# Moving the gathers for the last block's maxima from the AND blocks into the NOT half blocks

## The diff under test

The maxima of the last batch block are taken in the NOT phase. Each of the first three NOT blocks looks at its own 32 tiles and at 4 tiles of the last batch block (fields 0 to 3 of one row tile), so that a half block has 18 instead of 16; their indices are copied into `seen_ahead`. The last NOT block's first half looks at the remaining 20. In it the late gathers, maxima, the reduction over partitions and the second computing of scales leave the AND blocks, which become one loop; the last block's scale is known and used in the last NOT half block, where the reduction over partitions for X_PREV now comes.

```diff
@@ -97,17 +97,18 @@
 SEEN = F * RT
+SEEN_AHEAD = F // 2
+SEEN_BLOCK = SEEN + SEEN_AHEAD
+SEEN_HALF = SEEN_BLOCK // NOTS
+SEEN_LAST = SEEN - (BLOCKS - 1) * SEEN_AHEAD
+LAST_TILE = TILES - RT
 SEEN_RING = 3
-SEEN_IN = [len(range(q, SEEN, SEEN_RING)) for q in range(SEEN_RING)]
 SEEN_FIRST = [(0,), (1, 2), (3,), (4, 5), (6,), (7,), (8,), ()]
-SEEN_SECOND = [(), (), (), (9,), (10, 11), (12,), (13, 14), (15,)]
+SEEN_SECOND = [(), (), (9,), (10, 11), (12,), (13, 14), (15,), (16, 17)]
+LAST_SECOND = [(), (), (9,), (10, 11), (12, 13), (14, 15), (16, 17), (18, 19)]
 TAKE_AT = 5
 FIRST_AT = (1, 2, 3, 5)
 SECOND_AT = (1, 2, 3, 4)
-LATE = SEEN // NOTS
-LATE_BLOCKS = 2
-LATE_EACH = LATE // LATE_BLOCKS
-LATE_ASK, LATE_KNOWN = 15, 15
 PARTS = F + NOTS
...
@@ -177,10 +178,10 @@
         stage = sb("stage", [P, 2, RT, COLS], i32)
-        late_idx = sb("late_idx", [P, RT // NOTS, F], i32)
+        seen_ahead = sb("seen_ahead", [P, SEEN_AHEAD], i32)
         part_max = sb("part_max", [P, 14])
         all_max = sb("all_max", [P, 14])
-        piece = sb("piece", [P, 16])
+        piece = sb("piece", [P, SEEN_LAST + 1])
         up = sb("up", [P, 12])
...
@@ -506,6 +505,16 @@
                                           reduce_op=MAX).then_inc(max_known, 1)
+            def seen_row(n, last):
+
+                if last:
+                    t, f = (0, n) if n < F else (1 + (n - F) // SEEN_AHEAD, SEEN_AHEAD + (n - F) % SEEN_AHEAD)
+                elif n < SEEN:
+                    t, f = n // F, n % F
+                else:
+                    return seen_ahead[:, n - SEEN:n - SEEN + 1]
+                return stage[:, 0, t, C_ALL + f:C_ALL + f + 1]
+
             hold(idx_ready, 1)
...
@@ -520,24 +529,23 @@
                     hold(not_in[t], i * (16 * NOTS) + 32)
-                hold(seen_done, i * SEEN + 1)
+                hold(seen_done, i * SEEN_BLOCK + 1)
                 pool.tensor_copy(stage[:, 0, :, :], idx[:, bass.ds(i * RT, RT), :]).then_inc(staged, 1)
                 pool.tensor_copy(stage[:, 1, :, :], idx[:, bass.ds(i * RT + RT, RT), :]).then_inc(staged, 1)
-                if last:
-                    pool.tensor_copy(late_idx[:, :, :], idx[:, TILES - RT // NOTS:TILES, C_ALL:C_ALL + F]).then_inc(staged, 1)
-                hold(staged, i * 2 + (3 if last else 2))
+                if not last:
+                    pool.tensor_copy(seen_ahead[:, :], idx[:, bass.ds(i + (LAST_TILE + 1), 1), C_ALL:C_ALL + SEEN_AHEAD]
+                                     .rearrange("p t f -> p (t f)")).then_inc(staged, 1)
+                hold(staged, i * 3 + (2 if last else 3))
                 for j in range(NOTS):
                     asked = 5 + 3 * j
                     final = last and j == 1
                     def look(k):
-                        n = j * (SEEN // NOTS) + k
-                        t, f = n // F, n % F
-                        hold(seen_done, i * SEEN + max(n - 1, 1))
+                        n = j * SEEN_HALF + k
+                        hold(seen_done, i * SEEN_BLOCK + max(n - 1, 1))
                         if n == 2:
                             hold(third_clear, 1)
-                        gather(seen[n % SEEN_RING], table, ALL_ROWS - 1,
-                               stage[:, 0, t, C_ALL + f:C_ALL + f + 1]).then_inc(seen_in[n % SEEN_RING], 16)
+                        gather(seen[n % SEEN_RING], table, ALL_ROWS - 1, seen_row(n, last)).then_inc(seen_in[n % SEEN_RING], 16)
                     def next_rows(t):
...
@@ -556,13 +564,14 @@
                         over_partitions(X_JOB, 1, asked + 1, i, 3 * NOTS)
+                        over_partitions(X_PREV, 1, asked + 2, i, 3 * NOTS)
                         for t in range(1, RT):
...
                             first_fresh(t)
-                        over_partitions(X_JOB + 1, 1, asked + 2, i, 3 * NOTS)
+                        over_partitions(X_JOB + 1, 1, asked + 3, i, 3 * NOTS)
                         continue
...
@@ -592,7 +601,7 @@
                             at += 1
-                    for k in range(at, SEEN // NOTS):
+                    for k in range(at, SEEN_LAST if last else SEEN_HALF):
                         look(k)
...
@@ -617,20 +626,12 @@
                        stage[:, 0, t, C_REM + f:C_REM + f + 1]).then_inc(part_in[p % 2], 16)
-            def look_late(n):
-                if n >= 2:
-                    hold(late_done, n - 1)
-                if n == LATE_EACH:
-                    hold(and_out, 32)
-                gather(acc_rows[:, n % 2, :], table, ALL_ROWS - 1,
-                       late_idx[:, n // F, n % F:n % F + 1]).then_inc(late_in[n % 2], 16)
-
-            def and_block(i, late=False):
+            with pool.Fori(0, BLOCKS) as i:
                 hold(taken, i * R_AND + R0_AND)
                 hold(part_done, i * PARTS_BLOCK + 1)
                 pool.tensor_copy(stage[:, 0, :, :], idx[:, bass.ds(i * RT, RT), :]).then_inc(staged, 1)
                 pool.tensor_copy(stage[:, 1, :, :], idx[:, bass.ds(i * RT + RT, RT), :]).then_inc(staged, 1)
-                hold(staged, i * 2 + (2 * BLOCKS + 3))
+                hold(staged, i * 2 + (3 * BLOCKS + 1))
                 def place(n):
...
@@ -654,15 +655,6 @@
                         add_part(i, p)
-                    if late and k % 2 == 0 and k // 2 < LATE_EACH:
-                        look_late(i * LATE_EACH + k // 2)
-                    if late and i == LATE_BLOCKS - 1 and k == LATE_ASK:
-                        over_partitions(X_PREV, 1, 5 + 3 * NOTS * BLOCKS)
-
-            for n in range(LATE_BLOCKS):
-                and_block(n, late=True)
-            with pool.Fori(LATE_BLOCKS, BLOCKS) as i:
-                and_block(i)
             used = BLOCKS * TILES_AND // ROWS
...
@@ -1021,8 +1013,6 @@
             with act.Fori(0, BLOCKS) as i:
-                after(late_scaled, i + 1)
-
                 def split_row(r):
...
@@ -1047,7 +1037,6 @@
                         last.then_inc(act_freed, 1)
-                after(late_done, i * LATE_EACH + LATE_EACH)
                 act.wait_ge(and_out, i * 16 + 16)
...
@@ -1394,13 +1382,12 @@
                 V.tensor_tensor(Hb[:, 1, m, :], tmp[:, m % 2, :], Hb[:, 0, m, :], ALU.subtract).then_inc(h_split, 1)
-            def see(i, n):
+            def see(i, n, last=False):
                 q = n % SEEN_RING
-                dve.wait_ge(seen_in[q], i * (16 * SEEN_IN[q]) + 16 * (n // SEEN_RING + 1))
-                largest(col(piece, n % (SEEN // NOTS)) if n % (SEEN // NOTS) < 15 else col(field_run, 1),
-                        seen[q]).then_inc(seen_done, 1)
+                dve.wait_ge(seen_in[q], i * (16 * SEEN_BLOCK // SEEN_RING) + 16 * (n // SEEN_RING + 1))
+                largest(col(piece, n if last else n % SEEN_HALF), seen[q]).then_inc(seen_done, 1)
             def part(i, p):
...
@@ -1479,13 +1469,16 @@
                         for k in () if final else SEEN_FIRST[m]:
-                            see(i, j * (SEEN // NOTS) + k)
+                            see(i, j * SEEN_HALF + k, last)
                         if m == 1:
                             job_max(2 * j)
                         if m == 2:
                             job_scale(2 * j)
+                        if m == 1 and final:
+                            ask_for(1)
                         if m == RT and final:
-                            step(V.memset(col(x_max, BLOCKS), 1.0))
+                            known(1)
+                            step(V.tensor_copy(col(x_max, BLOCKS), col(all_max, X_PREV)))
                             step(V.tensor_copy(col(x_max, BLOCKS + 1), col(x_max, 1)))
...
@@ -1516,8 +1509,8 @@
                                 take_next(RT - 1)
-                            for k in () if final else SEEN_SECOND[n]:
-                                see(i, j * (SEEN // NOTS) + k)
+                            for k in () if final else (LAST_SECOND if last else SEEN_SECOND)[n]:
+                                see(i, j * SEEN_HALF + k, last)
                             if final and n in SECOND_AT:
...
@@ -1536,13 +1527,17 @@
                         continue
-                    dve.wait_ge(seen_done, i * SEEN + (1 + (j + 1) * (SEEN // NOTS)))
-                    step(V.tensor_reduce(col(field_run, 0), piece[:, 0:SEEN // NOTS - 1], AX.X, ALU.max), si, per)
-                    step(V.tensor_tensor(col(field_run, 0), col(field_run, 0), col(field_run, 1), ALU.max), si, per)
+                    dve.wait_ge(seen_done, i * SEEN_BLOCK + (1 + (SEEN_LAST if last else (j + 1) * SEEN_HALF)))
+                    here = SEEN_LAST if last else SEEN_HALF - j * SEEN_AHEAD
+                    step(V.tensor_reduce(col(field_run, 0), piece[:, 0:here], AX.X, ALU.max), si, per)
+                    if last:
+                        step(V.tensor_tensor(col(field_run, 0), col(field_run, 0), col(field_run, 1), ALU.max), si, per)
                     if j == 0:
```

(80 more changed lines are left out.)

## What the kernel has to compute

```python
e = stack([tbl_f[ids[:, f]] for f in range(8)], axis=1)             # 2048 x 8 x 1024
x_not = take(e, not_idx, axis=1)                                    # two fields
t = tanh(relu(x_not @ Wn1 + bn1) @ Wn2 + bn2)
iv = e.at[:, not_idx, :].set(t)

def pair_fuse(pairs, W1, b1, W2, b2):
    v = concatenate([take(iv, pairs[:, 0], axis=1), take(iv, pairs[:, 1], axis=1)], axis=-1)
    return relu(v @ W1 + b1) @ W2 + b2

and_out = pair_fuse(and_pairs, Wa1, ba1, Wa2, ba2)                  # two pairs
or_out = pair_fuse(or_pairs, Wo1, bo1, Wo2, bo2)                    # one pair
z = (and_out.sum(axis=1) + or_out.sum(axis=1) + einsum('bfh,f->bh', iv, remaining)) / count
h = maximum(concatenate([z, dense_ctx], axis=1) @ W_top1 + b_top1, 0.0)
y = maximum(h @ W_top2 + b_top2, 0.0) @ W_top3
```

## The kernel as it stood

| | before |
|---|---|
| median of 3 runs | 2104.41 us (2094.72 to 2112.14) |
| profiled execution, time | 2104.11 us |
| its span | 2102.3 us |
| TensorE (PE) busy | 2068.1 us, 98% |
| weight loads (PEld) | 928.7 us, 44% |
| VectorE (DVE) busy | 1025.9 us, 49% |
| ScalarE (ACT) busy | 535.3 us, 25% |
| GpSimd (POOL) busy | 624.1 us, 30% |
| q0 software DMA, packets, MB | 78336, 146.97 |
| granted clock of TensorE | 0.996 |

### Its profile

How to read it: one execution, slowest core, us unless ns; L and a number is a source line. 1 busy time by engine, 2 the same in 40 slices (tenths; PEclk the granted TensorE clock), 3 DMA queues, 4 the chain that set the end, 5 groups by cost and what they waited for, 6 DMA issues and landing times. The chain is left out here.

```text
span 2102.3 us, 25735 instructions
## 1 busy us (share of the span) xinstructions
PE 2068.1 (98%) x9184; PEld 928.7 (44%) x9184; DVE 1025.9 (49%) x1322; ACT 535.3 (25%) x634; POOL 624.1 (30%) x602
## 2 busy tenths in 40 slices
PE   8999999999999999999999998999999999999999
PEld 3444444444444444444444443444444444444444
DVE  7776756746756543565458446535551211112112
ACT  2642323323323231211222122113112212112121
POOL 0112133222322314544645355345431110101101
PEclk9999999999999999999999999999999999999999
DMA  8377576586575797783877388557966531715406
GB/s 345 100 202 221 151 240 201 178 259 176 191 221 163 222 234 218 171 183 105 187 139 187 93 158 159 93 130 155 216 202 204 115 100 43 151 40 101 111 23 107
DMA packets 417167, 341.29 MB, mean 162 GB/s; under 512 B 363560, under 2 KB 363944, under 8 KB 409148
## 3 DMA queue, kind: packets, MB, share of 16 engines
q1 hardware_dynamic: 333180, 169.43, 34.9%
q0 software_dynamic: 78336, 146.97, 24.4%
q10 hardware_dynamic: 5568, 23.76, 3.0%
HBM read 348.26 MB, written 50.43 MB: 190 GB/s over the span
## 5 line engine op out<-in xcount | busy, mean ns | idle before, releaser
L696 PE MATMUL mm<-X,W 128*128 128x512 f16 x5952 | 1293.0, 380 | 13.8 <-DMA X<-halves 10.1
L696 PEld LDWEIGHTS mm<-X,W 128*128 128x128 f16 x5952 | 582.7, 98 | 723.4 <-issue 18.2
L696 PE MATMUL mm<-W,Hb 128*128 128x512 f16 x1536 | 335.0, 380 | 3.0 <-DVE Hb L1395 3.0
L491 POOL DMA_INDIRECT rows<-in_table,stage x135 | 149.0, 1104 | 452.7 <-DVE X L1344 159.5
L1395 DVE TENSOR_TENSOR Hb<-tmp,Hb 128x512 f16<-128x512 f32 x128 | 88.3, 690 | 330.4 <-ACT tmp L1090 278.8
L696 PEld LDWEIGHTS mm<-W,Hb 128*128 128x128 f16 x1536 | 150.4, 98 | 186.3 <-DVE Hb L1395 4.5
L696 PE MATMUL mm<-Hb,Fw 128*128 128x512 f16 x768 | 171.2, 382 | 4.2 <-DVE Hb L1603 4.1
L1413 DVE SCALAR_TENSOR_TENSOR Wt<-rows,few,Wt 128x1024 f32<-128x1024 f32 x80 | 102.7, 1283 | 108.2 <-DMA rows<-in_table,stage 104.5
L491 POOL DMA_INDIRECT side<-in_table,stage x102 | 110.3, 1081 | 118.3 <-issue 97.2
L1413 DVE SCALAR_TENSOR_TENSOR Wt<-side,few,Wt 128x1024 f32<-128x1024 f32 x80 | 102.8, 1284 | 53.5 <-DMA side<-in_table,stage 40.5
L710 PE MATMUL mm<-Wt,X 128*128 128x512 f32 x256 | 114.1, 607 | 9.7 <-DMA X<-in_w2ta 7.5
(11 more groups left out here) (195 smaller groups left out, 1477.4 us busy)
## 6 DMA issues: line engine op xcount, KB each, us to landing
X<-in_pair_w SPq DMA_DIRECT2D x16, 1024.0 KB, 8.4
pair_split<-X SPq DMA_DIRECT2D x16, 1024.0 KB
t_rows<-acc ACTq DMA_DIRECT2D x32, 512.0 KB
W<-pair_split SPq DMA_DIRECT2D x16, 1024.0 KB, 8.3
W<-in_wn SPq DMA_DIRECT2D x2, 4096.0 KB, 18.7
Wt<-b_row POOLq DMA_DIRECT2D x16, 512.0 KB, 5.4
rem_split<-rows SPq DMA_DIRECT2D x12, 512.0 KB, 5.7
X<-in_w2ta SPq DMA_DIRECT2D x8, 512.0 KB, 10.8
```

What stands on the lines that cost most here:

```text
L491: return pool.indirect_dma_start(dst, None, source, bass.IndirectOffsetOnAxis(ap=index, axis=0), bounds_check=bound, oob_is_err=False)
L696: last = pe.matmul(bank, a(pa), b(pb), start=(n == 0), stop=(n == 3 * len(pairs) - 1 and not more))
```

## On the chip

New time over old: 1.0102, so slower.

| | before | after |
|---|---|---|
| median of 20 runs each | 2103.34 us (2084.39 to 2121.76) | 2124.14 us (2113.31 to 2131.28) |
| ratio of the times, 95% interval | | 1.0102 (1.0084 to 1.0121) |
| span of the profiled execution | 2102.3 us | 2127.6 us |
| setup, to the first fp16 product | 123.6 us | 126.5 us |
| NOT phase | 668.3 us | 697.8 us |

The kernel is 1.0% slower, 20.8 us by the medians. The phases are read from TensorE's timeline (the NOT phase from the first fp16 product to the first of the AND blocks). The two traces lie 25.3 us apart, and the NOT phase alone holds 29.6 us more.

A forecast was written before the change was run, and what follows sets the result against it. The prediction took TensorE, busy 98% of the span, to bound the kernel. From 2104.4 us it took 9.3 us for the AND blocks and added 1 us for the NOT phase: 2096 us, with 2087 to 2108 holding it 8 times in 10.

The forecast's parts named there:

- TensorE is the bound, only its idle time counts: Whole kernel: TensorE is busy 98% of the span, so the change can only give back or cost TensorE idle time.
- The AND blocks give back 9.3 us: AND blocks 0 and 1: without late work they become like block 2, TensorE idle time falling from 15.1 to about 5.8 us.
- Two more maxima fit into a NOT half block: NOT half block: two more maxima of 1.22 us each raise VectorE's busy time from 52.89 to 55.3 of 83 us.
- the banks ahead should cover most. I add 1 us: Last NOT block's first half: four more maxima, 4.9 us and perhaps as much waiting, mostly covered by filled banks; cost 1 us.
- The way to the other side: NOT half blocks: gathers fall behind their ring of three, TensorE idles 2 to 3 us in each of eight; 2115 us; slower by over 1%: 0.05.

## Afterwards

### Why the prediction was wrong

**The main cause.** The change made the kernel 1.0% slower (2103.34 to 2124.14 us) because, in the NOT phase, VectorE and GpSimd came to wait on each other through the order of their queues. The diff did more than add maxima: it also shifted the places of tiles 9 to 15 in VectorE's second layer by one product group. VectorE then wanted tile 12 (the 13th gathered tile of a half block) right behind the maximum of a slice of weights. The gather of tile 12 stood on GpSimd behind the reduction of that very maximum over partitions and two more row gathers. VectorE stood 7.9 to 9.4 us at that place in each of the seven half blocks that look at tiles, where it had stood 2.0 to 4.1 us before, and was late into the next half block, so that TensorE had to wait there for the low fp16 halves that VectorE makes. The shift brought VectorE a second wait, of 4.5 to 5.3 us at tile 9 where it had been at most 0.7, but a wait of that size is in the kernel without a loss too (last row below).

A NOT half block without such a loss takes 82.88 us. Summed over the seven half blocks after the first, the traces (one of each kernel) show this much above 82.88 us each:

| kernel | us above, seven half blocks | ratio to the kernel before |
|---|---|---|
| before | 0.9 | |
| changed: 18 maxima, places shifted | 30.3 | 1.0102 (1.0084 to 1.0121) |
| before, with the places alone shifted | 17.5 | 1.0136 (1.0060 to 1.0212) |
| changed, with the gather of tile 12 alone issued ahead of the reduction (the wait went over to tile 13) | 21.2 | 1.0106 (1.0016 to 1.0196) |
| changed, with the old places put back | 7.9 | 1.0029 (0.9987 to 1.0072) |
| changed, with the gathers of tiles 12 to 14 issued ahead of the reduction | 0.9 | 1.0001 (0.9968 to 1.0034) |

The last row shows that neither the moved work nor its places cost TensorE anything once GpSimd's order fits: TensorE's idle time before second-layer products is 1.5 us there instead of 21.2. With GpSimd's order as it was, the shift alone makes over half of these 30.3 us and the added maxima alone about a quarter; together they cost more than their sum.

**TensorE is the bound, only its idle time counts: right, with something left out.** Where TensorE idled in the NOT phase it also ran slower behind the gap. These are stretches of the changed kernel's trace in the half block from 299.56 to 390.31 us:

```profile
core 0: us, PE busy (x) PEld busy (x) DVE busy (x) ACT busy (x) POOL busy (x), PEclk, DMA share, GB/s
346.00:351.00 5.00, 1.11 (x4) 0.35 (x5) 5.00 (x6) 1.17 (x2) 0.00 (x0) 0.83 0.55 105
351.00:356.00 5.00, 5.00 (x13) 1.82 (x12) 2.88 (x3) 1.63 (x2) 0.00 (x0) 0.50 1.05 196
356.00:361.00 5.00, 5.00 (x25) 2.20 (x23) 0.78 (x2) 0.60 (x1) 0.00 (x0) 0.98 0.89 227
```

TensorE had idled 4.8 us in two gaps (2.74 and 2.10 us, with 0.82 us of products between them). The granted clock then stood at 0.50 (the 1.2 GHz level) for 5 us, in which 13 products were made, and 25 in the next 5 us. Over the phase the second-layer products were busy 9.1 us longer (344.1 against 335.0 us); with 18.2 us more idle time before them (21.2 against 3.0) and 1.9 us of gaps in the last half block's first layer, that is the 29.6 us of the NOT phase but for 0.3. The Trainium skill, "TensorE: Matmul & The Clock Gate", section "What's actually happening", gives the same two levels, half clock when idle and full clock when busy; by that, the trace agrees.

**The AND blocks give back 9.3 us: not decided, and badly founded.** The prediction took this from three stretches of one trace: without late work, AND blocks 0 and 1 would idle as little as block 2. Leaving the late gathers out of the kernel before, with nothing in their place, took 0.38% off (0.04 to 0.73%), about 8 us, but anything from 1 to 15. The term was read from the idle time at the borders of single AND blocks in one trace, and those move by themselves: the 7.30 us wait for a turned half, charged to the late work, is in the changed kernel's trace too, with 7.07 us. The AND phase with the same code and late work took 853.7 us in one trace and 842.9 us in another; five traces without the late work have 836.5 to 846.2 us.

**Two more maxima fit into a NOT half block: right as to room, not as the diff placed them.** VectorE was to be busy for 55.3 of 83 us. With the three gathers early, all the moved maxima in the NOT phase left it at 664.9 us, against 668.3 before; with only the old places put back it was 675.8.

**"the banks ahead should cover most. I add 1 us": the step that failed.** For the NOT phase the prediction put down 1 us: VectorE has the time for two more maxima, and at the end of the last block's first half the idle time behind a wait covers most of the four more. This term measured 29.6 us between the two traces. It priced the added maxima by their busy time and by one wait at the end of a half, and took the rest of the half block as unchanged. The wait of 4.10 us that it read there was already the one at tile 12, which stands in each of the seven half blocks before (2.0 to 4.1 us) and which the shift made longer. The diff had the shifted list of places in plain sight, and GpSimd's unchanged order had the reduction ahead of the gather of tile 12; the page before already charged to VectorE 174.7 of the 269.3 us that GpSimd stood idle ahead of its reductions. The Trainium skill, "PSUM — Partial Sum Buffer", section "Engine vs sequencer instructions", says that the queues of ScalarE, VectorE and GpSimd are strict FIFO. Nothing in a trace here contradicts it, and it is the rule to which the term owed a check: two such queues that wait on each other have to be read side by side.

**The way to the other side.** The prediction named one: gathers fall behind their ring of three buffers, TensorE idles 2 to 3 us in each of eight half blocks, 2115 us, with a chance of 0.05 for slower by over 1%. The symptom and its place were right. The main cause was not the ring but the order of GpSimd's queue; the ring shows with the old places put back, in a wait of up to 7.05 us at tile 17. The slower clock behind the gaps was missing. The measured time is outside the range of 2087 to 2108.

**What stays open.** The kernel with the three gathers early has the AND blocks without the late work and a NOT phase no longer than before, so it should stand some 8 us below before; it measured level with it (0.9968 to 1.0034), and its setup was 4.8 us longer in the one trace (128.4 against 123.6 us). Whether that saving is smaller than 8 us or hidden in the spread of the runs was not settled. In the changed kernel the first half blocks (j = 0) of the last three blocks took 6.6 to 8.3 us more than 82.88 and the second ones of all four 0.2 to 2.8; that the copying of indices at a block's start is the reason was not tried.

### What to carry to other kernels

When a diff moves where one in-order engine consumes, lay its list of places beside the issuing engine's list: for each item ask what the issuer itself waits for between two issues, and whether the consumer supplies it only just before. Added work can be free on an engine that idles a third of the time, as it was here once the order fitted, but a wait put into the middle of its queue delays all that follows. Here 8 to 9 us at one place were far more than the idle time that VectorE had before the next half block's first low half (2.5 to 2.8 us in five of the eight half blocks before). Issue prefetches before any step that waits for the consumer; and do not price a phase by waits that one trace shows at its borders, unless a second trace of the same code has them too.

### What the runs showed of the hardware

- In the changed kernel an indirect gather of 128 rows of 4 KB mostly is 0.99 us on GpSimd with 0.30 us between two, and lands a median of 5.0 to 5.4 us after its issue (5.4 to 5.6 us before). The one that VectorE waited for longest stood behind two other row gathers, and its maximum started 6.6 us after its issue (291.56 to 298.16).
- Gaps of TensorE can cost more than their length. In the changed kernel, half blocks with 3.9 us and more of gaps in the second layer took another 2.7 to 3.0 us, those with 2.4 us or less at most 0.4, but for the very first half block (2.5 us of gaps, another 2.0). The sum of the gaps does not settle it: in the other kernels half blocks with 2.6 to 2.9 us of gaps took another 0.4 us in one case and 2.0 in three.
- One code's AND phase differs from trace to trace by 10.8 us (853.7 and 842.9), and the setup took between 123.4 and 128.4 us over the seven kernels, whose setup code is the same. A difference of under 10 us in these two phases of one trace says nothing here. The NOT half blocks are steadier: wherever TensorE had no gap they took 82.87 to 82.89 us, but for one of 83.06, and the phase with the same code took 668.3 and 666.7 us.
